# Two 256-column matmuls in place of each 512-column one in an adaptive-FFN kernel

## The diff under test

Each 512-column matmul of `feed0`, `feed1_high` and `feed1_low` is issued as two of 256 columns, into the two halves of the same PSUM bank, one right after the other with the same stationary chunk. The flag that begins an accumulation stands on the first half of the first chunk alone. The last tile's feed1, which went by halves before, keeps its shape and order. Nothing else is touched.

```diff
                     for a in (a_high, a_low):
-                        last = nc.tensor.matmul(f0_ps[:, :], y0_high[:, k * P:(k + 1) * P], a[:, k, :],
-                                                start=(k == 0 and a is a_high), stop=(k == CHUNKS - 1 and a is a_low))
+                        for half, columns in enumerate(halves):
+                            last = nc.tensor.matmul(f0_ps[:, columns], y0_high[:, k * P:(k + 1) * P], a[:, k, columns],
+                                                    start=(k == 0 and a is a_high and half == 0),
+                                                    stop=(k == CHUNKS - 1 and a is a_low), skip_group_check=True)
...
                 for k in range(CHUNKS):
-                    nc.tensor.matmul(f0_ps[:, :], y0_low[:, k * P:(k + 1) * P], a_high[:, k, :], start=False, stop=False)
+                    for columns in halves:
+                        nc.tensor.matmul(f0_ps[:, columns], y0_low[:, k * P:(k + 1) * P], a_high[:, k, columns],
+                                         start=False, stop=False, skip_group_check=True)
...
-            def feed1_high(count, to=f1_ps[:, :], columns=slice(0, T)):
+            def feed1_high(count, to=f1_ps, sides=halves):
                 pe.wait_ge(y1_high_ready, count)
                 for k in range(CHUNKS):
-                    nc.tensor.matmul(to, y1_high[:, k * P:(k + 1) * P], b_sign[:, k, columns], start=(k == 0), stop=False)
+                    for n, columns in enumerate(sides):
+                        nc.tensor.matmul(to[:, columns] if to is f1_ps else to, y1_high[:, k * P:(k + 1) * P], b_sign[:, k, columns],
+                                         start=(k == 0 and n == 0), stop=False, skip_group_check=True)
...
-            def feed1_low(count, to=f1_ps[:, :], columns=slice(0, T)):
+            def feed1_low(count, to=f1_ps, sides=halves):
                 pe.wait_ge(y1_low_ready, count)
                 for k in range(CHUNKS):
-                    last = nc.tensor.matmul(to, y1_low[:, k * P:(k + 1) * P], b_sign[:, k, columns],
-                                            start=False, stop=(k == CHUNKS - 1))
+                    for columns in sides:
+                        last = nc.tensor.matmul(to[:, columns] if to is f1_ps else to, y1_low[:, k * P:(k + 1) * P], b_sign[:, k, columns],
+                                                start=False, stop=(k == CHUNKS - 1), skip_group_check=True)
                 last.then_inc(fed1, 1)
```

More of the change, by code:

```diff
@@ L520, in _ @@
             for half in range(2):
-                feed1_high(TILES, end_ps[half], halves[half])
+                feed1_high(TILES, end_ps[half], [halves[half]])
             for half in range(2):
-                feed1_low(TILES, end_ps[half], halves[half])
+                feed1_low(TILES, end_ps[half], [halves[half]])
 INPUTS = ["x", "itok_B_0_15", "itok_B_0_30", "L0_cond_weights", "L0_ffn_W_base", "L0_ffn_b_base", "L0_ffn_enc0",
```

## What the kernel has to compute

```
y0 = einsum('bct,bcd->bdt', x, weights0[condition])        # 32 x 32 mix chosen per sample
x  = x + y0 @ A + b_base                                   # A: 512 x 512
y1 = einsum('bct,bcd->bdt', x, weights1[subjects])
x  = x + scale * (y1 @ B)                                  # B: 512 x 512, entries +1 and -1
```

## Baseline

| | |
|---|---|
| Time, median of 3 runs | 230.73 us (230.68 to 230.92) |
| Span of the profiled execution | 229.0 us (its own time outside the span is not listed) |
| PE busy | 221.5 us, 97% of the span, 1206 matmul rows |
| PEld busy | 185.7 us, 81%, 1206 weight loads |
| DVE, ACT, POOL busy | 99.7, 75.1, 111.6 us (44, 33, 49%) |
| Chain that ended last | PE 95%, DMA 3% |
| HBM traffic | 12.06 MB read, 8.39 MB written |

### Profiler output for the unedited kernel

How to read it: one execution, slowest core, us unless ns; L and a number is a source line. 1 busy time by engine, 2 the same in 40 slices (tenths; PEclk the granted TensorE clock), 3 DMA queues, 4 the chain that set the end, 5 groups by cost and what they waited for, 6 DMA issues and landing times.

```text
span 229.0 us, 3592 instructions
## 1 busy us (share of the span) xinstructions
PE 221.5 (97%) x1206; PEld 185.7 (81%) x1206; DVE 99.7 (44%) x150; ACT 75.1 (33%) x199; POOL 111.6 (49%) x135
## 2 busy tenths in 40 slices
PE   7499999999999999999999999999999999999995
PEld 2376888888888888888888888888888888888884
DVE  2325634434343434434343434434344444434334
ACT  0228433322333233322333333322333333322211
POOL 5466834555545444555545445555545444522200
PEclk9999999999999999999999999999999999999999
DMA  2972032123323322223322331223323232123112
GB/s 43 315 254 52 9 93 72 69 66 94 97 94 97 97 80 73 78 67 94 97 95 97 97 94 58 77 69 94 97 94 97 97 88 71 69 67 92 46 46 93
DMA packets 14789, 20.51 MB, mean 90 GB/s; under 512 B 2808, under 2 KB 6280, under 8 KB 14784
## 3 DMA queue, kind: packets, MB, share of 16 engines
q1 hardware_dynamic: 11312, 18.03, 24.6%
q0 software_dynamic: 2112, 1.11, 2.4%
q10 hardware_dynamic: 1360, 1.31, 2.0%
HBM read 12.06 MB, written 8.39 MB: 89 GB/s over the span
## 4 chain that ended last, share of the span: by engine, by line
PE 95%; DMA 3%; DVE 0%; issue 0%; SPq 0%
PE f_ps L452 26%; PE y_ps L432 25%; PE f_ps L462 13%; PE f_ps L474 13%; PE f_ps L469 13%; DMA w_sb<-in_L_ffn_W_base 3%; PE a_ps L488 2%; PE a_ps L414 1%; PE y_ps L426 1%; DVE x L398 0%; PE a_ps L469 0%; PE f_ps L426 0%; PE f_ps L407 0%; PE a_ps L474 0%; SPq L165 0%
## 5 line engine op out<-in xcount | busy, mean ns | idle before, releaser
L228 POOL TENSOR_TENSOR x<-x_in,bias 128x512 f32<-128x512 f32 x32 | 40.8, 1275 | 81.1 <-issue 46.6
L221 POOL DMA_INDIRECT gathered<-in_L_cond_weights,row_now x58 | 56.5, 973 | 13.2 <-issue 9.2
L452 PE MATMUL f_ps<-a_high,y_high 128*128 128x512 f32 x128 | 53.5, 418 | 0.0
L452 PE MATMUL f_ps<-a_low,y_high 128*128 128x512 f32 x128 | 50.4, 394 | 0.0
L364 DVE TENSOR_TENSOR x<-f_ps,x 128x512 f32<-128x512 f32 x32 | 22.1, 692 | 49.7 <-PE f_ps L452 48.1
L290 ACT ACTIVATE y_high<-y_ps 128x512 fp32r<-128x512 f32 x32 | 19.1, 597 | 69.4 <-PE y_ps L432 69.4
L286 ACT ACTIVATE y_high<-y_ps 128x512 fp32r<-128x512 f32 x32 | 19.1, 597 | 61.7 <-PE y_ps L432 59.7
L469 PE MATMUL f_ps<-b_sign,y_high 128*128 128x512 f32 x124 | 36.3, 414 | 0.0
L432 PEld LDWEIGHTS y_ps<-blocks,x_in 128*128 128x128 f32 x256 | 33.5, 191 | 3.3 <-issue 0.5
L432 PEld LDWEIGHTS y_ps<-blocks,x 128*128 128x128 f32 x256 | 33.3, 191 | 3.2 <-DVE x L364 0.5
L462 PE MATMUL f_ps<-a_high,y_low 128*128 128x512 f32 x128 | 35.0, 394 | 0.0
(11 more groups left out here) (46 smaller groups left out, 78.3 us busy)
## 6 DMA issues: line engine op xcount, KB each, us to landing
x_in<-in_x SPq DMA_DIRECT2D x31, 256.0 KB
out_x<-x SPq DMA_DIRECT2D x31, 256.0 KB, 2.0
gathered<-in_L_cond_weights,row_now POOLq DMA_INDIRECT x58
w_sb<-in_L_ffn_W_base SPq DMA_DIRECT2D x1, 512.0 KB
w_sb<-in_L_ffn_W_base ACTq DMA_DIRECT2D x1, 512.0 KB
basis_sb<-in_fourier_basis ACTq DMA_DIRECT2D x1, 257.0 KB
basis_sb<-in_fourier_basis SPq DMA_DIRECT2D x1, 257.0 KB
x_in<-in_x ACTq DMA_DIRECT2D x1, 256.0 KB
```

What stands on the lines that cost most here:

```text
L221: nc.gpsimd.indirect_dma_start(gathered[:, slot, layer, :], None, mix_rows[layer], IndirectOffsetOnAxis(rows[:, layer:layer + 1].bitcast(u ...
L228: nc.gpsimd.tensor_tensor(out=x1[:, slot, :], in0=x_in[:, slot, :], in1=bias[:, :], op=ALU.add).then_inc(biased, 1)
L452: last = nc.tensor.matmul(f0_ps[:, :], y0_high[:, k * P:(k + 1) * P], a[:, k, :], start=(k == 0 and a is a_high), stop=(k == CHUNKS - 1 an ...
```

## Forecast, written ahead of the run

PE's pace was taken to bound the kernel. 632 pairs at 0.0017 us gave +1.1 us, flags, semaphores and edges nothing: 229.0 + 1.1 = 230.1 us in the span, 231.8 us as a median, range 226.9 to 233.3.

## Timing with the edit

New time over old: 0.9945, so faster.

The kernel with every dense matmul in halves takes **229.81 us** (median of 4 executions, 229.76 to 229.93) against 230.82 us (230.68 to 231.08) before: a ratio of 0.9945, interval 0.9927 to 0.9963. It is 0.55% faster in these executions. The forecast was 231.8, slower than before; the time lies within the stated range, but the direction was wrong.

What follows compares the result with a forecast made beforehand.

Steps and rivals of the forecast that it cites:

- what bounds the kernel: Whole loop: PE, busy for 97% of the span, never waits from the first dense product to the last tile.
- the margins of ACT, DVE and SP: In a loop tile, other engines' results are ready 1.8 us or more before use; at least 1.6 us stays.
- p: Time per 256-column matmul in the dense products, taken as 0.1175 us; the change costs 632 x (2p - 0.2333) us.
- halves under 0.1163 in the loop: Sign of error: loop halves running at under 0.1163 us (or over 0.119) would make the prediction wrong.
- faster: Every feed in the loop: halves settle at the pace of their loads, 0.112 to 0.114 us; -3.3 us, 227.4; chance 0.27.
- Same: All dense products: columns alone decide, two halves cost 0.2333 us like one whole; time 230.7 us; chance 0.23.
- The slow start throughout: Every half in the feeds pays the slow first steps of L469, 0.12 us; time 234.9 us; chance 0.06.
- Instruction fetch: Loop turns: the longer instruction list no longer stays on chip, 9 refetches in the open, +9.8 us, 241.6; chance 0.03.
- edges: From a mix's last pass to a feed's second matmul, 64 places: put at nothing, at most 0.2 us.
- flags: Halves without a begin flag start on cleared columns of the same bank: no added instruction or wait, nothing.
- The rule of the Trainium skill: Dense products: N columns cost N / 2.4 ns plus about 2.5 ns, so splitting 632 matmuls adds 1.6 us.

## Review

### Why the prediction was wrong

**Right: what bounds the kernel.** PE's pace goes into the time in full. There are 1838 matmuls, the waits are the two of the earlier trace rows, and the margins of ACT, DVE and SP held. The one open price was p, and the change does cost the sum over 632 pairs of their difference to 0.2333.

**Wrong: one p for all halves.** The sum took p = 0.1175 throughout, from L474, and set L469 aside as a beginning. Both rows were right, each for one of two paces: feed0's 384 pairs ran at 0.1134, feed1's 248 at 0.118. The prediction had named halves under 0.1163 in the loop as a sign of being wrong, and feed0's are. In its own form the two paces are 384 x (0.2268 - 0.2333) = -2.5 and 248 x (0.2356 - 0.2333) = +0.6 us. The slower first halves behind a mix, with 0.121 and 0.117 before the lower pace sets in, make -2.0 and +0.8 of it, taken over 32 and 30 tiles from the starts. That the time fell inside the range is no merit of the sum: the range reached over both signs, and the result is a mean of two prices, one of them on the other side of 0.2333. The step that failed is the sentence "Since the 512-column pace is the same 0.233 in feed0 and in feed1, I read it as a limit on columns, below which a stream of halves can't stay for long". The loop's feed0 stays below it for all its 32 groups, and 512 columns in two halves cost 0.227. So 0.233 isn't set by the columns alone. The trace before had a mark of this that the mean hides: in the tile of the earlier trace rows the starts of feed0's whole matmuls lie 0.233 or 0.234 apart behind the first, those of feed1's by turns 0.229 to 0.232 and 0.236. That these are the same two states isn't shown.

**The rival "faster"** had the mechanism for feed0, the lower pace of L469, and the place, every feed in the loop. It holds for one feed of two; for all halves at the lower pace it gave 227.4, and the nearest to that is the cheap kind of the run with mix0 ahead of the last chunks, 228.4. **"Same"** would have needed 0.1167, which no loop group has; the mean of the two paces, weighted 384 to 248, is 0.1152. **The slow start throughout**, 0.12, is confined to the first two steps of a group. **Instruction fetch** is excluded: q8 brought four pieces instead of two, none of them from 60 to 200 us, while the loop runs, and PE waits for none. The edges and the flags cost nothing that a row shows.

**The rule of the Trainium skill** on the page "TensorE: Matmul & The Clock Gate", section "Back-to-back issue gap", gave +1.6 us for 632 pairs. The trace disagrees with it in sign for feed0 (-6.5 ns a pair) and agrees in direction for feed1 (+2.3 ns a pair), and no run here has one constant gap for both. The section gives that formula as the gap of an isolated matmul, and for a stream of loads and matmuls, which this kernel is, it gives about 131 ns at 512 columns; the 233 measured here bear out neither.

**Shown, and not shown.** Shown: two paces, 0.1134 and 0.118, in the same lines; the pace goes over from feed0 to feed1_high where no mix is between; in the loop, where both feeds go by even halves and are long enough to tell, a feed behind a stretch of 8, 16 or 24 mix passes takes the other pace than the halves ahead of that stretch had; and the first feed0 has the one or the other with the same work on PE ahead of it. Excluded: operands, bank, ACT's read beside it, the granted clock. Only argued: that one program draws its pace anew in each execution, and that the unprofiled kinds are the reverse of the profiled ones; their times fit to 0.3 us, but for the two of the changed kernel at 230.5. Open: what in the engine holds the pace, and what draws it at the start. The reading isn't a law either. A group can go over from the upper pace to the lower by itself, as the run with uneven pieces shows. It also fails in some places where PE pauses near a mix. Between the first two feed0 groups stand 16 passes with a pause among them, and the second group repeats the pace of the first in all eight traces that have this. At the end of the changed kernel L481 follows a mix and keeps the 0.114 of the L474 ahead of it, with a pause on the other side of that mix. In the kernel before, L469 and L474 differ with no mix but a pause of some 0.1 us between them. A pause behind the mix doesn't do it: in the run with ACT's late read PE pauses 0.12 us behind each mix1 of the loop, and the pace turns all the same. No run tries a pause alone.

### What to carry to other kernels

Splitting a long matmul into halves doesn't have a single price: where the load of the weights and the columns of a piece take nearly the same time, look for more than one steady pace in every group of rows, and don't drop a row because another looks steadier. A gain of half a per cent from that needs many executions: one profile shows one of its kinds, and the first four executions of this change had none of the dear ones that were four of the next twelve. Here halving feed0 alone (0.991) or keeping the feeds together (0.988) measured better than halving all as it stood (0.997 over the twelve). The latter also had an execution at 233.20. The former had none such in four, which are too few to call it safe.

### What was not expected of the hardware

- Matmuls of 256 columns with a load each have two steady paces at the same granted clock, 0.1134 and 0.118 us, 4% apart. In the loop eight mix passes, which themselves run at 0.112 in both cases, turn one into the other; the upper can also fall to the lower within a group, over a step of 0.122.
- Which pace a feed gets isn't fixed by its own instructions or by those ahead of it: the first feed0, with the same list on PE up to its end, has 0.1134 in some traces and 0.118 in others. The times of one program fit that: the kernel with feed1 alone by halves lay at 229.5 to 230.0 in eight executions and at 231.5 to 231.8 in four.
- 512 columns in two halves can be cheaper than in one matmul (0.227 against 0.233 us), though they need twice the loads, while 320 and 192 cost 0.258.
